# The last stage of a graph network: node rows scaled in feature-major form, 24 places for finished rows, one matmul for message and gate

**Trace summary.** How to read it: one execution, slowest core, us unless ns; L and a number is a source line. 1 busy time by engine, 2 the same in 40 slices (tenths; PEclk the granted TensorE clock), 3 DMA queues, 4 the chain that set the end, 5 groups by cost and what they waited for, 6 DMA issues and landing times. The chain is left out here.

```text
span 3486.2 us, 49454 instructions
## 1 busy us (share of the span) xinstructions
PE 2828.0 (81%) x13076; PEld 1422.2 (41%) x13076; DVE 2771.5 (80%) x4488; ACT 1694.3 (49%) x3638; POOL 2150.9 (62%) x1964
## 2 busy tenths in 40 slices
PE   5776899999899876996899997666666388888887
PEld 0002344444444444442344442444443245545454
DVE  8994788888889874564456665999998499999996
ACT  5664555555555531442455553333333266666664
POOL 6777777777777773777000001888888775655555
PEclk9999999999999975998899998788887689898988
DMA  7884333333333221643333333666666344444442
GB/s 223 247 250 123 82 88 91 91 88 88 90 88 91 82 58 52 196 131 87 100 110 110 110 109 97 194 202 200 200 199 191 98 143 134 139 139 132 141 134 78
DMA packets 351673, 453.83 MB, mean 130 GB/s; under 512 B 84215, under 2 KB 185318, under 8 KB 351466
## 3 DMA queue, kind: packets, MB, share of 16 engines
q10 hardware_dynamic: 166014, 258.72, 23.3%
q1 hardware_dynamic: 122732, 133.74, 12.2%
q0 software_dynamic: 62720, 58.88, 8.3%
HBM read 287.97 MB, written 168.59 MB: 131 GB/s over the span
## 5 line engine op out<-in xcount | busy, mean ns | idle before, releaser
L462 POOL DMA_INDIRECT Gr<-in_x,gidx x784 | 835.7, 1066 | 257.8 <-issue 231.7
L1418 POOL DMA_INDIRECT Gr<-y_rows,gidx x392 | 496.3, 1266 | 614.0 <-DMA gidx<-in_src_groups 494.9
L1429 POOL DMA_INDIRECT out_rows<-Oe,sidx x392 | 425.7, 1086 | 276.2 <-ACT Oe L1493 181.4
L1111 ACT ACTIVATE R<-ps,b1c 128x512 f32<-128x512 f32 x294 | 202.2, 690 | 348.6 <-PE ps L1222 333.1
L1222 PE MATMUL ps<-XT,w 64*128 64x512 f32 x1176 | 293.8, 618 | 0.0
L1211 PE MATMUL ps<-R,w 128*64 128x512 f32 x1176 | 286.2, 607 | 1.2 <-ACT R L1111 0.7
L1160 DVE TENSOR_SCALAR R<-ps,b1c 128x512 f32<-128x512 f32 x294 | 220.6, 751 | 81.6 <-PE ps L1222 76.4
L1074 POOL DMA_INDIRECT z_rows<-late,late_idx x208 | 202.7, 974 | 115.2 <-issue 65.9
L773 DVE TENSOR_TENSOR_SCAN GM<-ps,GM,X_nodes 128x512 f32<-128x512 f32 x194 | 247.5, 1276 | 1.0 <-ACT ps L670 0.4
L472 POOL DMA_INDIRECT z_rows<-Os,oidx x184 | 190.3, 1034 | 63.6 <-issue 53.4
L553 PE MATMUL ps<-wfq,GM 128*128 128x64 f32 x1568 | 223.1, 304 | 2.3 <-DVE GM L773 2.3
(11 more groups left out here) (226 smaller groups left out, 6700.3 us busy)
## 6 DMA issues: line engine op xcount, KB each, us to landing
X_nodes<-in_x ACTq DMA_DIRECT2D x196, 256.0 KB, 3.1
X_edges<-x_ends ACTq DMA_DIRECT2D x196, 256.0 KB, 2.7
z_rows<-hn ACTq DMA_DIRECT2D x98, 256.0 KB, 2.1
x_ends<-Gr SPq DMA_DIRECT2D x98, 256.0 KB, 2.1
Zt<-z_rows SPq DMA_DIRECT2D x98, 256.0 KB
y_rows<-Y SPq DMA_DIRECT2D x98, 256.0 KB
Y_nodes<-y_rows ACTq DMA_DIRECT2D x98, 256.0 KB, 3.2
out_rows<-On ACTq DMA_DIRECT2D x98, 256.0 KB
```

The costliest lines, as they stand in the source:

```text
L462: eng.indirect_dma_start(out=Gr[:, t.slot(), 2 * g + side, :], out_offset=None, in_=a["x"], in_offset=bass.IndirectOffsetOnAxis(ap=gidx[:, ...
L1111: eng.activation(R[:, t.slot(1, 2), 0, k], pH[2 * k][:, :], ACT.Relu, bias=b1c[:, k:k + 1]).then_inc(relu_a, 1)
L1418: eng.indirect_dma_start(out=Gr[:, i % RING, g, :], out_offset=None, in_=y_rows, in_offset=bass.IndirectOffsetOnAxis(ap=gidx[:, EU - 1 - i ...
L1429: eng.indirect_dma_start(out=out, out_offset=bass.IndirectOffsetOnAxis(ap=sidx[:, i, g:g + 1], axis=0), in_=Oe[:, i % RING, g, :], in_offs ...
```

**Old kernel.**

| | us |
|---|---|
| time, median of 3 (range) | 3472.88 (3470.78 to 3476.72) |
| the profiled execution | 3487.94 |
| its span | 3486.2 |
| TensorE (PE) / VectorE (DVE) busy in the span | 2828.0 / 2771.5 |
| ScalarE (ACT) / GpSimd (POOL) busy in the span | 1694.3 / 2150.9 |
| edge part, 3200 to 3300 us: PE / DVE / ACT busy of 100 us | 86.31 / 97.46 / 62.73 |
| edge part, 2740 to 2780 us: PE / DVE / POOL busy of 40 us | 0.00 / 0.62 / 30.77 |

**Computes.**

```python
# end of layer 0:  x = x + batch_norm(y, gamma2, beta2)
h = jnp.maximum(_layernorm(x, axis=-1), 0.0)
proj = h @ W_kernel + W_bias                 # 64 -> 4 * 64
hh, Q, K, V = jnp.split(proj, 4, axis=-1)
edges = Q[receivers] + K[senders] + (edge_features @ We_kernel + We_bias)
eta = jax.nn.sigmoid(edges)
nodes = hh + segment_sum(eta * V[senders], receivers, num_segments=num_nodes)
x = x + nodes
```

**Change tried.** The stage before now also stores y with features along the partitions (`y_cols`, out of the tile `YT` that it already had). In the node part, ScalarE scales and shifts such a tile in one activation with a scale and a bias per partition (`col2`), TensorE turns it back into rows with four transposes, and VectorE adds x out of PSUM; three VectorE passes (scale, add x, add shift) become one. Loads are issued at another place of ScalarE's step. The ring of finished rows gets 24 places in place of 4. In the edge part, value and key products of an edge unit are made by one matmul into the two halves of a PSUM bank, and the gate's chain reads the upper half; the query product is added to that half as before.

```diff
     y_rows = dram("y_rows", (NP, D))
+    y_cols = dram("y_cols", (NT, P, 512))
...
                         else:
+                            eng.dma_start(y_cols[i - ET], YT[:, t.slot(4)]).then_inc(cols_stored[t.slot(4)], 16)
...
                             eng.wait_ge(yy_ready, n - RING + 1)
+                            eng.wait_ge(cols_stored[s], 16 * (n // RING))
...
             sm = sb(c, "sm", [P, RING, UNIT])
-            EX = sb(c, "EX", [D, 2, UNIT])
-            SP = sb(c, "SP", [D, 2, UNIT])
+            EX = sb(c, "EX", [P, 2, UNIT])[D:P]
+            SP = sb(c, "SP", [P, 2, UNIT])[D:P]
             GT = sb(c, "GT", [D, 2, UNIT])
             AG = sb(c, "AG", [P, RING, UNIT])
-            Oe = sb(c, "Oe", [P, RING, GROUPS, D])
+            HELD_OUT = 24
+            Oe = sb(c, "Oe", [P, HELD_OUT, GROUPS, D])
             fold2 = sb(c, "fold2", [1, 2, D])
-            pT, pE, pV, pO = ps[0:2], ps[2:4], ps[4:6], ps[6:8]
+            fold2t = sb(c, "fold2t", [1, 2, 2, D])
+            col2 = sb(c, "col2", [P, 2])
+            pT, pVE, pO = ps[0:2], ps[4:6], ps[6:8]
             pS, pD = ps[0], ps[1]
+            pY = ps[2:4]
...
+                def load(t, lag):
+                    await_free(eng, n_.xf_ready, t, lag)
+                    for dst, src in ((n_.Y, y_cols), (n_.X, tiles(a["x"]))):
+                        eng.dma_start(dst[:, t.slot(lag)].rearrange("p j d -> p (j d)"),
+                                      src[t.unit(lag)]).then_inc(n_.loaded[t.slot(lag)], 16)
+
                 def nodes(t):
-                    if t.has(0, NT):
-                        await_free(eng, n_.v2_ready, t, 0)
-                        for dst, src in ((n_.X, a["x"]), (n_.Y, y_rows)):
-                            eng.dma_start(dst[:, t.slot()].rearrange("p j d -> p (j d)"),
-                                          tiles(src)[t.unit()]).then_inc(n_.loaded[t.slot()], 16)
+                    if t.first(0):
+                        load(t, 0)
+                    if t.has(1, NT):
+                        y = n_.Y[:, t.slot(1)].rearrange("p j d -> p (j d)")
+                        await_slot(eng, n_.loaded, t, 1, 32)
+                        eng.activation(y, y, ACT.Identity, bias=col2[:, 1:2], scale=col2[:, 0:1]).then_inc(y_scaled, 1)
                     if t.has(4, NT):
                         await_unit(eng, turned, t, 4)
                         await_free(eng, proj_ready, t, 4)
...
                         deviation(eng, t, n_)
                     if t.has(2, NT):
                         square(eng, t, n_)
+                    if t.has(-1, NT):
+                        load(t, -1)
                     if t.has(7, NT):
                         await_unit(eng, on_ready, t, 7)
                         eng.dma_start(tiles(out)[t.unit(7)], On[:, t.slot(7)]).then_inc(rows_stored[t.slot(7)], 16)
...
                         await_unit(eng, out_ready, t, 7)
-                        await_slot_free(eng, scattered, t, 7, 16 * GROUPS)
-                        eng.activation(Oe[:, t.slot(7)].rearrange("p g d -> p (g d)"),
+                        u = t.unit(7)
+                        if u >= HELD_OUT:
+                            eng.wait_ge(scattered[u % HELD_OUT], 16 * GROUPS * (u // HELD_OUT))
+                        eng.activation(Oe[:, u % HELD_OUT].rearrange("p g d -> p (g d)"),
                                        pO[t.slot(7, 2)][:, 0:GROUPS * D], ACT.Copy).then_inc(oe_ready, 1)
                     if t.has(0, EU):
...
                         s2 = t.slot(5, 2)
                         await_unit(eng, edge_ready, t, 5)
                         await_free(eng, softplus_ready, t, 5, 2)
-                        eng.activation(EX[:, s2], pE[s2][0:D, :], ACT.Exp,
+                        eng.activation(EX[:, s2], pVE[s2][D:P, :], ACT.Exp,
                                        bias=bt[:, 2:3], scale=-1.0).then_inc(ex_ready, 1)
                         await_unit(eng, ex_ready, t, 5)
                         await_free(eng, gate_ready, t, 5, 2)
-                        eng.activation(SP[:, s2], EX[:, s2], ACT.Ln, bias=ones[0:D, 0:1]
+                        eng.activation(SP[:, s2], EX[:, s2], ACT.Ln, bias=ones[D:P, 0:1]
                                        ).then_inc(softplus_ready, 1)
                         await_unit(eng, softplus_ready, t, 5)
                         await_free(eng, ms_ready, t, 5, 2)
...
                 fold_shift(link, eng, st, st[:, 8], vec2[:, 0], vec2[:, 1], off2[:, :], fold2[:, 0], fold2[:, 1])
+                for q in range(2):
+                    link(eng.tensor_copy(fold2t[:, :, q], fold2[:, :, :]))
                 eng.sem_inc(folded, 1)
                 eng.wait_ge(spread, 1)
+                eng.tensor_copy(col2[:, :], pO[1][:, 0:2]).then_inc(col2_ready, 1)
...
                 def nodes(t):
-                    if t.has(2, NT):
-                        await_slot(eng, n_.loaded, t, 2, 32)
-                        if not t.first(2):
-                            await_unit(eng, n_.v2_ready, t, 3)
-                        eng.tensor_tensor(n_.v1[:, :, :], n_.Y[:, t.slot(2)],
-                                          sc2b[:, :].unsqueeze(1).to_broadcast([P, ROWS, D]),
-                                          ALU.mult).then_inc(n_.v1_ready, 1)
                     if t.has(6, NT):
                         await_unit(eng, proj_ready, t, 6)
                         await_slot_free(eng, rows_stored, t, 6)
                         eng.tensor_tensor(On[:, t.slot(6)], n_.xf[:, t.slot(6)].rearrange("p j d -> p (j d)"),
                                           pO[t.slot(6, 2)][:, :], ALU.add).then_inc(on_ready, 1)
                     if t.has(2, NT):
-                        plus_x(eng, t, n_)
+                        await_slot(eng, n_.loaded, t, 2, 32)
+                        await_unit(eng, y_turned, t, 2)
+                        await_free(eng, on_ready, t, 2)
+                        eng.tensor_tensor(n_.xf[:, t.slot(2)].rearrange("p j d -> p (j d)"),
+                                          n_.X[:, t.slot(2)].rearrange("p j d -> p (j d)"),
+                                          pY[t.slot(2, 2)][:, :], ALU.add).then_inc(n_.xf_ready, 1)
                     if t.has(4, NT):
...
-                        plus_shift(eng, t, n_)
+                        row_sums(eng, t, n_)
                     if t.has(3, NT):
                         sum_squares(eng, t, n_)
-                    if t.has(2, NT):
-                        row_sums(eng, t, n_)
                     if t.has(2, NT):
                         center(eng, t, n_)
 
...
                 eng.matmul(pO[0][:, 0:2 * D], ones[0:1, :], fold2[:, :, :].rearrange("o k d -> o (k d)"),
-                           start=True, stop=True).then_inc(spread, 1)
+                           start=True, stop=True)
+                for k in range(2):
+                    mm = eng.matmul(pO[1][:, k:k + 1], fold2t[:, k].rearrange("o t d -> o (t d)"), ones[0:1, 0:1],
+                                    start=True, stop=True)
+                mm.then_inc(spread, 1)
                 eng.wait_ge(w_zeroed, ZEROED)
                 eng.wait_ge(w_loaded, 16 * LOADS)
 
                 def nodes(t):
+                    if t.has(1, NT):
+                        await_unit(eng, y_scaled, t, 1)
+                        await_free(eng, n_.xf_ready, t, 1, 2)
+                        for g in range(4):
+                            mm = eng.transpose(pY[t.slot(1, 2)][:, g * P:g * P + P],
+                                               n_.Y[:, t.slot(1), 2 * g:2 * g + 2].rearrange("p j d -> p (j d)"),
+                                               ident[:, :])
+                        mm.then_inc(y_turned, 1)
                     if t.has(5, NT):
                         await_unit(eng, ht_ready, t, 5)
                         await_free(eng, on_ready, t, 5, 2)
...
                         await_free(eng, ag_ready, t, 5, 2)
-                        eng.matmul(pV[s2][0:D, :], wv[:, :], HS[:, s], start=True, stop=True)
-                        eng.matmul(pE[s2][0:D, :], wke[:, :], HS[:, s], start=True, stop=False)
+                        eng.matmul(pVE[s2][:, :], wve[:, :, :].rearrange("p k d -> p (k d)"), HS[:, s],
+                                   start=True, stop=False, skip_group_check=True)
                         await_unit(eng, hold_ready, t, 5)
-                        eng.matmul(pE[s2][0:D, :], wq[:, :], HD[:, s], start=False, stop=True
+                        eng.matmul(pVE[s2][D:P, :], wq[:, :], HD[:, s], start=False, stop=True, skip_group_check=True
                                    ).then_inc(edge_ready, 1)
                     if t.has(4, EU):
```

More of the change, by code:

```diff
@@ L992, in build @@
             y_stored = sems(c, "y_stored")
+            cols_stored = sems(c, "cols_stored")
             turned = sem(c, "turned3")
@@ L1064, in _ @@
                     eng.wait_ge(y_stored[s], 16 * len(range(s, TT, RING)))
```

(41 more changed lines are left out.)

**Estimate beforehand.** It took the node part to be bound by the sum of TensorE's and ScalarE's work, 7.4 us a step against 4.9. The sum 3473 + 245 - 50 - 15 gave about 3650 us, range 3560 to 3735.

**Effect.** Slower: a run takes 7.9% more time than it did.

The changed kernel takes 3754.82 us (median of 4 runs, 3748.72 to 3757.76) beside 3474.8 us of the kernel before in the same session: ratio 1.079, 95% interval 1.0765 to 1.0814. It is 280 us slower; 3650 was forecast, with 3735 as the upper end.

A forecast was written before the change was run, and what follows sets the result against it.

The forecast's parts named there:

- The main cause: Node part: TensorE and ScalarE tied into one ring, a step costing the sum of both; +245 us over 98 tiles.
- The step costs TensorE's turn plus ScalarE's turn: Node part of the last stage: both engines' work adds up to 7.4 us a step (6.6 to 8.3) against 4.9.
- the price of ScalarE's turn: Node part: 1.0 us eviction through deviation, square and scaling 0.6 us each, three DMA issues of some 0.4 us partly hidden.
- TensorE's turn, 4.7 us: Node part: new transposes 0.92 us, projection about 3.2 us (2.5 to 3.2 at a higher clock), old transposes 0.92 us.
- VectorE would be left with about 3.7 us a tile: Node part: two of VectorE's eight passes go, about 1.2 us of 4.9 us a tile, leaving some 3.7 us.
- The other side: Node part: ScalarE gets ahead, the ring stays open, TensorE's 4.4 us a tile sets the pace; 3350 us; faster given 0.10.
- the wait for places: Edge part: 47.8 us waiting for finished-row places while GpSimd gathered would go, since gathers end before the longer node part; -50 us.
- fewer matmuls: Edge part, where VectorE is nearly full: the smaller matmul count gives perhaps 15 us.
- The column stores cost nothing: Stage before the last: the added column stores lie under a TensorE-bound stage; no term in the sum.

**Why the prediction was right on the cause and too low on the size.**

The main cause stands as forecast. The change put a scaling by ScalarE at the head of its step and a transposition of that tile at the head of TensorE's; ScalarE's other work of the step waits for TensorE's last transposes, and the next scaling stands behind that work. The two engines take turns in a ring of waits, and a node tile takes 8.2 us in place of 4.9 (798.3 us in place of 470.9 from the first to the last addition of a finished tile). Proof: with the transposition moved one step later and nothing else changed, the kernel took 3319.37 us in place of 3754.82, and TensorE's wait for the scaling fell from 83.0 us to 0.2 us in a stretch of 200 us.

- *The step costs TensorE's turn plus ScalarE's turn, 7.4 us (6.6 to 8.3).* The form was right, the size too small: a step in the middle took 8.5 us. **The step that failed is the price of ScalarE's turn.** With TensorE's turn at 0.92 + 2.85 + 0.92 = 4.7 us (the projection in the middle of its 2.5 to 3.2), 2.7 us were left for ScalarE's; it measured 3.5, TensorE's wait of 83.0 us over 23.5 steps. The forecast said that the three DMA issues, about 0.4 us each, are "partly hidden under the square", which left some 0.5 us of them; the trace has 1.08 us of idle ScalarE ahead of the scaling. And the scaling was priced like the eviction, 0.6 us, and took 0.81. These two make up the 0.8 us.
- *TensorE's turn, 4.7 us.* It measured 5.0. The projection was to take 3.2 us or, at a higher clock, less; the granted clock was lower instead (0.69 in place of 0.85 from 2400 to 2500 us), and from the bias matmuls' start to the last product's end it took 3.4 us in a short step. The two turns together are 1.1 us over the forecast in a step of the middle and, with the shorter first and last steps, 0.8 on the mean: 327.4 us in place of 245, some 80 of the 105 us by which the forecast missed. The rest is not placed: the traces differ by 260.7 us where the medians differ by 280.
- That the issues lie on the ring of waits was shown by moving them behind the scaling: 3600.65 us, 154 us less. About two thirds of that is TensorE's wait (2.4 us a step in place of 3.5), the rest its own turn (4.4 us in place of 5.0).
- On the scaling's price the Trainium skill (*ScalarE: Activation LUTs*, "What ACT_TABLE_LOAD costs") has a rule that the forecast did not use: each per-partition scale or bias adds about 93 ns to an activation. The trace agrees: 813 ns with two such operands beside 597 ns for the eviction and 622 ns for the square, both of the same shape with none.
- On the issues the Trainium skill (*DMA: Bandwidth & Descriptors*, "Issuing engines are not separate DMA queues") says that the sequencer time to initiate a DMA "is usually small relative to the DMA itself". The trace agrees: an issue took 0.34 to 0.40 us, and the two loads 2.7 and 3.3 us from issue to landing. But three issues in a row left ScalarE idle for 1.08 us ahead of a scaling that TensorE was waiting for, step after step.
- *VectorE would be left with about 3.7 us a tile.* Right: with the transposition one step later it set the pace, busy 97.29 of 100 us, with 3.75 us a tile.
- *The other side: if the ring of waits does not close, TensorE's 4.4 us a tile set the node part, 3350 us.* It did close. Opened by the later transposition it gave 3319 us, near that figure but for another reason: VectorE set the pace. TensorE needed 3.2 us a tile, since its granted clock was 1.00 and a bias matmul took 644 ns in place of 1061; the 4.4 us had been worked out from a step with most of TensorE's work at a lower clock (0.55 from 2501.0 to 2504.5 us of the kernel before).
- *The edge part gives 50 us for the wait for places and 15 us for fewer matmuls.* Right in the sum: 66.2 us in the traces, and with the edge half of the change alone the kernel took 3421.8 us, 59 us less than the kernel before. No run shows how the sum splits into its two terms. The reason given for the 50 us holds: beside the long node part nothing waits for a place, since the gathers are over by then, and the 24 places are not needed; with four places the changed kernel took 3749.53 us, the same within its interval.
- *The column stores cost nothing.* No reason from a row was given. It was right as far as the start of the last stage shows it: the addition of its first finished tile starts at 2196.0 us beside 2196.5. In the three other traces with the column stores it starts at 2194.1, 2202.4 and 2206.9, so a few us either way are not told apart.

**What to carry to other kernels.**

When an operation is moved from a full engine to idle ones, write down each engine's order within a step and follow the waits: if engine A's first operation feeds engine B's first, and B's last feeds A's next, the step costs the sum of both, however idle either looks. Give the hand-over one step of slack (consume in one step what was made in the step before) and the same instructions run side by side. On such a ring of waits everything between two waits counts, DMA issues included; place them behind the operation that the other engine waits for.

**What the runs showed of the hardware that was not expected.**

TensorE's granted clock differed with the waits in its step, and its turn with it. From 2300 to 2500 us, in the node part, the clock was 0.85 in the kernel before, 0.70 in the changed kernel, 0.75 with the three issues behind the scaling and 1.00 with the transposition one step later; TensorE waited 3.5 us in every step of the changed kernel, and 0.2 to 0.4 us at a time in the timeline of the last. A bias matmul took 808, 1061, 1061 and 644 ns on the mean. The same matmuls kept TensorE busy 5.0 us a tile at 0.70, 4.4 at 0.75 and 3.2 at 1.00. So, as an estimate from these rows, up to 1.8 us of the 8.5 went with the lower clock; no run here holds the clock still while the wait goes, so the clock's share of the loss is not shown.

Windows of two steps of the changed kernel, TensorE alone (columns: window, its length, busy time and instructions, clock, DMA share, rate):

```profile
core 0: us, PE busy (x), PEclk, DMA share, GB/s
2491.50:2493.00 1.50, 0.00 (x0) 1.00 0.28 79
2493.50:2494.50 1.00, 0.00 (x0) 0.50 0.91 260
2494.50:2500.00 5.50, 5.34 (x18) 0.50 0.42 141
2500.50:2503.00 2.50, 0.00 (x0) 1.00 0.46 132
2503.50:2504.00 0.50, 0.50 (x4) 0.68 0.81 291
2504.00:2507.00 3.00, 3.00 (x10) 0.50 0.41 137
```

So the mean of 0.70 is a mixture of the two levels, 0.50 (1.2 GHz) and 1.00 (2.4 GHz). In the first of the two steps the clock falls while TensorE waits, and the whole turn runs at 0.50; in the second it is 1.00 in the wait and falls just after the turn has begun at 2503.40 us. The Trainium skill (*TensorE: Matmul & The Clock Gate*, "HAM oscillation — how this bites in real kernels") describes a kernel whose clock falls in the wait of every round, so that each round starts at the lower level. The trace agrees for the first of these steps, and for the second only in that most of its work ran at the lower level.
